# A graph attention layer on one core: one gathered tile in 64 is fetched by plain row DMAs of SyncE and ScalarE

### What does this kernel compute?

```python
h = relu(layernorm(x))                       # (12500, 128)
hp = (h @ W_node.T).reshape(N, 4, 32)
e = (edge_attr @ W_edge.T).reshape(E, 4, 32)
h_src, h_tgt = hp[src], hp[dst]              # the gather by source
att = sum(concatenate([h_src, h_tgt, e], -1) * a, -1)
att = where(att > 0, att, 0.2 * att)
m = maximum(segment_max(att, dst), 0.0)
ex = exp(att - m[dst])
denom = segment_sum(ex, dst) + (E - deg)[:, None] * exp(-m)
h_prime = segment_sum(ex / denom[dst] * h_src, dst)
out = x + h_prime.reshape(N, 128)
```

### What was edited?

In every second super from number 3 on (3, 5, ..., 51; 25 of them) the first tile of the last group is not gathered by GpSimd. Its 128 source numbers are loaded at the start, multiplied by the row size on VectorE, written to DRAM, and read back super by super as byte offsets into one partition. SyncE issues 80 and ScalarE 48 plain DMAs of one row (528 bytes) each, half of them in each of the two supers before; in a super SyncE issues 12, 8, 12 and 8 in the four steps and ScalarE 8, 4, 8 and 4, just ahead of its wait for `ab_log`. `landed` waits for these as well. ScalarE's loop now has four supers in its body instead of one, as SyncE's had before, and the loads of loop bounds are checked. In the diff below, lines of context are cut, and with them hunks that only pass the new array along or allocate its tiles.

```diff
--- before.py
+++ after.py
@@ -67,6 +67,14 @@
 LAST_TILES = -(-(N_EDGES - (GROUPS - 1) * GROUP) // P)
 LAST_LANDED = (GPS - 1) * TILES + LAST_TILES
+HAND_FIRST = 3
+HANDS = (SUPERS - HAND_FIRST + 1) // 2
+HAND_SLOT = GPS - 1
+HALF = P // 2
+SP_PARTS, ACT_PARTS = (12, 8, 12, 8), (8, 4, 8, 4)
+SP_HALF, ACT_HALF = sum(SP_PARTS), sum(ACT_PARTS)
+assert SP_HALF + ACT_HALF == HALF
+ROW_BYTES = 4 * ROW
 NEG = -3.0e38
 EPS = 1e-5
...
@@ -80,11 +88,13 @@
-def load(nc, e, numbers, largest):
+def load(nc, e, numbers, largest, checked=False):
     _, got = nc.values_load_multi_w_load_instructions(
         numbers, engines=[e.engine],
         skip_runtime_bounds_check_because="the tables are clamped to these bounds")
+    if checked:
+        return [nc.s_assert_within(v, 0, most) for v, most in zip(got, largest)]
     return [nc.s_assert_within(v, 0, most, skip_runtime_bounds_check_because="clamped tables")
             for v, most in zip(got, largest)]
...
@@ -104,8 +114,10 @@
-def build(nc, x, x_rows, src_l, dst_l, dst_groups, dst_first, dst_last, edges, w_node, w_edge, a, out):
+def build(nc, x, x_rows, src_l, hand, dst_l, dst_groups, dst_first, dst_last, edges, w_node, w_edge, a, out):
     table = nc.dram_tensor("h_table", (WINDOWS * P, ROW), F32, kind="Internal").ap()
+    table_bytes = table.rearrange("(o r) d -> o (r d)", o=1).bitcast(U8)
+    hand_at = nc.dram_tensor("hand_at", (HANDS, P), I32, kind="Internal").ap()
     terms = nc.dram_tensor("dst_terms", (GROUPS, TERMS, GROUP), BF16, kind="Internal").ap()
     place_terms = nc.dram_tensor("place_terms", (TERMS + 2, P), BF16, kind="Internal").ap()
...
@@ -265,14 +279,18 @@
         d_idx = [sem(f"d_idx{i}") for i in range(RING)]
         d_early = sem("d_early")
+        d_hand_in, d_hand_at, d_hand_offs = (
+            sem(n) for n in ("d_hand_in", "d_hand_at", "d_hand_offs"))
+        d_hand_sp = [sem(f"d_hand_sp{i}") for i in range(2)]
+        d_hand_act = [sem(f"d_hand_act{i}") for i in range(2)]
         d_gath = [sem(f"d_gath{i}") for i in range(RING)]
         n_pe = sem("n_pe")
...
         gathered, = own_sems("SP", "", "gathered")
         n_const, = own_sems("Pool", "", "n_const")
-        (n_flags, n_bits, n_place, n_set, n_stat, n_cen, n_wt, n_var, n_rstd, n_s2, z_cols_done, scan_f,
+        (n_flags, n_bits, n_place, n_hand, n_set, n_stat, n_cen, n_wt, n_var, n_rstd, n_s2, z_cols_done, scan_f,
          scan_b, released) = own_sems(
-            "DVE", "", "n_flags n_bits n_place n_set n_stat n_cen n_wt n_var n_rstd n_s2 z_cols_done scan_f "
+            "DVE", "", "n_flags n_bits n_place n_hand n_set n_stat n_cen n_wt n_var n_rstd n_s2 z_cols_done scan_f "
             "scan_b released")
         n_sqrt, n_relu, n_arow, n_turned, n_last, n_terms, z_ready = own_sems(
...
@@ -309,6 +327,19 @@
             e.sem_inc(passed, 1)
+
+        def rows_by_hand(e, landed_sem, which, first, count):
+
+            offs = load(nc, e, hand_offs[0:1, which, first:first + count],
+                        [WINDOWS * P * ROW_BYTES - ROW_BYTES] * count)
+            slot = (RING - 1, 1)[which] * GPS + HAND_SLOT
+            for k, off in enumerate(offs):
+                e.dma_start(gath[first + k:first + k + 1, slot, 0:ROW].bitcast(U8),
+                            table_bytes[:, bass.ds(off, ROW_BYTES)]).then_inc(landed_sem, 16)
+
+        def hand_tile(i, q):
+
+            return i * 2 + (-1, 0, 0, 1)[q], (1, 0, 0, 1)[q]
         turned_rows = ((bank_rn, 0, 0, GROUP - 1), (bank_p, 1, 0, 512), (bank_s, 1, 512, 511))
...
@@ -429,13 +461,25 @@
             def landed(b, i, q, last_turn):
-                n = LAST_LANDED if last_turn and q == RING - 1 else GPS * TILES
-                less = (EARLY - GPS) * TILES if q == 1 else 0
-                e.wait_ge(d_gath[q], i * (GPS * TILES * 16) + (n - less) * 16)
+                each = GPS * TILES - q % 2
+                n = LAST_LANDED - 1 if last_turn and q == RING - 1 else each
+                less = (EARLY - GPS) * TILES - 1 if q == 1 else 0
+                e.wait_ge(d_gath[q], i * (each * 16) + (n - less) * 16)
+                settle(e)
+                if q == RING - 1 or (q == 1 and not (isinstance(i, int) and i == 0)):
+                    which, tiles = (0, i + 1) if q == RING - 1 else (1, i)
+                    e.wait_ge(d_hand_sp[which], tiles * (2 * SP_HALF * 16))
+                    settle(e)
+                    e.wait_ge(d_hand_act[which], tiles * (2 * ACT_HALF * 16))
                 e.sem_inc(gathered, 1)
                 if not last_turn:
                     e.dma_start(idx[:, q, :], src_l[:, bass.ds(b + RING, 1), :].rearrange(
                         "p o c -> p (o c)")).then_inc(d_idx[q], 16)
+
+            def hand_offsets(tile, which):
+
+                e.dma_start(hand_offs[:, which, :], hand_at[bass.ds(tile, 1), :]
+                            ).then_inc(d_hand_offs, 16)
             def next_edges(b):
...
@@ -472,10 +516,36 @@
                 b = i * RING + q
                 final = last_turn and q == RING - 1
-                walk(nc, e, bounds, b - 1, pair,
-                     (None if final else lambda: next_terms(b, q), None,
-                      None if final else lambda: next_edges(b),
-                      lambda: landed(b, i, q, last_turn)))
+
+                def by_hand(k):
+                    if final:
+                        return
+                    tile, which = hand_tile(i, q)
+                    if k == 0 and q % 2:
+                        wait(e, released, b + 2)
+                        settle(e)
+                        e.wait_ge(d_hand_offs, tile * 16 + 16)
+                        settle(e)
+                    if k == 0 and q % 2 == 0 and not (last_turn and q == RING - 2):
+                        hand_offsets(tile + 1, 1 - which)
+                    rows_by_hand(e, d_hand_sp[which], which,
+                                 (1 - q % 2) * HALF + sum(SP_PARTS[:k]), SP_PARTS[k])
+
+                def step_0():
+                    if not final:
+                        next_terms(b, q)
+                    by_hand(0)
+
+                def step_2():
+                    if not final:
+                        next_edges(b)
+                    by_hand(2)
+
+                def step_3():
+                    landed(b, i, q, last_turn)
+                    by_hand(3)
+
+                walk(nc, e, bounds, b - 1, pair, (step_0, lambda: by_hand(1), step_2, step_3))
                 if not final:
                     next_resets(b)
...
@@ -485,7 +555,11 @@
             wait(e, n_const, N_CONST + 1)
             e.sem_inc(d_out, 32)
+            wait(e, n_hand, 1)
+            e.dma_start(hand_at, hand_rows[:, :]).then_inc(d_hand_at, 16)
             e.wait_ge(d_fill, 16 * CHUNKS)
+            e.wait_ge(d_hand_at, 16)
+            hand_offsets(0, 0)
             for q in range(1, RING):
                 feed(0, q, False)
...
@@ -545,7 +619,9 @@
                         settle(e)
                     last = last_turn and q == RING - 1 and g == GPS - 1
-                    for t in range(LAST_TILES if last else TILES):
+                    by_hand = g == HAND_SLOT and q % 2 == 1 and not (
+                        isinstance(i, int) and i == 0 and q == 1)
+                    for t in range(1 if by_hand else 0, LAST_TILES if last else TILES):
                         if t == TILES // 2 and not (isinstance(i, int) and i == 0):
                             wait(e, s_a, ahead - LEAD + 2)
...
@@ -790,6 +866,10 @@
             chain(e.memset(bounds[:, 0:1], 0))
+            e.wait_ge(d_hand_in, 16)
+            e.tensor_scalar(hand_rows[:, :], hand_rows[:, :], float(ROW_BYTES), None, ALU.mult
+                            ).then_inc(n_hand, 1)
+
             chain(e.memset(live[:, :], 0.0))
             for m in m_run:
...
@@ -1175,6 +1255,8 @@
                     live_s2((w_b, w_c)[q], s + 3)
                     matched(s_2)
+                    if beside[q][2]:
+                        beside[q][2]()
                     factors(s, s_1)
                     widened(1 - q, s, s_2)
...
@@ -1225,13 +1307,30 @@
                 e.copy(onehot[buf][:, :, :], onehot_b[buf][:, :, :]).then_inc(s_of, 1)
-            def beside(b, slot0):
+            def feed(i, q, last_turn):
+                b, slot0 = i * RING + q, q * GPS
+                final = last_turn and q == RING - 1
+
                 def step_3():
                     z_copies(b, slot0)
                     z_maxima(b, slot0)
-                return ((None, None), (lambda: z_places(b, slot0), None), (None, None),
-                        (step_3, None))
+                def by_hand(k):
+                    if final:
+                        return
+                    tile, which = hand_tile(i, q)
+                    if k == 0 and q % 2:
+                        wait(e, released, b + 2)
+                        settle(e)
+                        e.wait_ge(d_hand_offs, tile * 16 + 16)
+                        settle(e)
```

(37 more changed lines are left out.)

### Where does the old version spend its time?

One profiled execution on the slowest core, in us unless ns is written; L12 is line 12 of the kernel. 1 busy time (PEld: TensorE's weight loads), 2 busy tenths in 40 slices (PEclk: granted clock), 3 DMA queues, 4 the chain that ended last, 5 costly groups with the idle time before them and its releaser, 6 DMA issues.

```text
span 2135.9 us, 37087 instructions
## 1 busy us (share of the span) xinstructions
PE 1374.8 (64%) x8347; PEld 1130.8 (53%) x8348; DVE 1561.8 (73%) x4473; ACT 816.6 (38%) x2343; POOL 1582.3 (74%) x1672
## 2 busy tenths in 40 slices
PE   7456677667666566666666566666676575665676
PEld 6345565456555455555555455555455464554555
DVE  8779998676676676676776776776776776776777
ACT  7734445243243243343343343343343333333333
POOL 7777777777777777777777777777777777777771
PEclk9757776656656566656565666666556665565656
DMA  9943333333333333333333333333333333333331
GB/s 268 309 156 96 113 113 115 89 92 110 89 93 108 88 92 108 90 92 107 90 92 108 90 91 108 90 92 107 90 91 108 90 90 108 91 91 107 90 90 30
DMA packets 122508, 228.14 MB, mean 107 GB/s; under 512 B 41332, under 2 KB 81141, under 8 KB 115717
## 3 DMA queue, kind: packets, MB, share of 16 engines
q0 software_dynamic: 53152, 112.28, 20.9%
q1 hardware_dynamic: 67593, 113.48, 15.6%
q10 hardware_dynamic: 1732, 2.05, 0.3%
HBM read 182.00 MB, written 45.68 MB: 107 GB/s over the span
## 4 chain that ended last, share of the span: by engine, by line
POOL 69%; issue 23%; DVE 3%; DMA 1%; PE 1%; POOLq 1%; ACT 1%; SPq 1%; DVEq 0%; ACTq 0%
POOL gath L552 67%; POOL gath L524 2%; DMA resets<-ef 1%; SPq L416 1%; ACT gath L1092 0%; DVE vals L939 0%; POOLq L307 0%; POOLq L311 0%; PE bank_rn L1322 0%; DVE bank_rn L819 0%; DMA ef<-in_edges 0%; DVEq L85 0%; PE bank_p L1379 0%; DMA gath<-in_x_rows,idx 0%; DMA gath<-h_table,idx 0%
## 5 line engine op out<-in xcount | busy, mean ns | idle before, releaser
L552 POOL DMA_INDIRECT gath<-h_table,idx x1621 | 1533.7, 946 | 494.3 <-issue 493.1
L1197 ACT ACTIVATE ab<-ab_log 128x8 f32<-128x8 f32 x209 | 43.6, 208 | 1056.6 <-DVE ab_log L866 1056.6
L1379 PEld LDWEIGHTS bank_p<-vals,onehot 128*128 128x128 f32 x1664 | 377.8, 328 | 88.0 <-DVE vals L939 63.9
L1379 PE MATMUL bank_p<-vals,onehot 128*128 128x137 f32 x1664 | 407.6, 437 | 1.8 <-DVE vals L939 1.8
L1379 PEld LDWEIGHTS bank_w<-vals,onehot 128*128 128x128 f32 x1664 | 305.1, 271 | 98.7 <-DVE vals L939 61.1
L1379 PE MATMUL bank_w<-vals,onehot 128*128 128x137 f32 x1664 | 330.8, 374 | 26.4 <-DVE vals L939 26.3
L1330 PE MATMUL bank_rn<-ident,z_cols 128*16 128x128 f32 x416 | 94.0, 404 | 349.0 <-DVE z_cols L812 348.0
L812 DVE TENSOR_TENSOR z_cols<-bank_rn,gath 128x128 f32<-128x128 f32 x52 | 15.1, 290 | 378.4 <-SPq L435 378.4
L831 DVE SCALAR_TENSOR_TENSOR onehot_bits<-bank_w,tables,zz 128x1024 bf16 (+1 forms) x209 | 268.3, 1284 | 20.5 <-ACT zz L1148 1.2
L1355 PE MATMUL bank_s<-s_live,onehot_bits 128*128 128x24 bf16 x1672 | 80.2, 182 | 296.7 <-ACT onehot_bits L1219 273.1
L1330 PEld LDWEIGHTS bank_rn<-ident,z_cols 128*16 128x16 f32 x416 | 47.0, 123 | 387.3 <-DVE z_cols L812 363.3
(11 more groups left out here) (184 smaller groups left out, 1688.5 us busy)
## 6 DMA issues: line engine op xcount, KB each, us to landing
ef<-in_edges SPq DMA_DIRECT2D x52, 1024.0 KB, 5.3
out_x<-x_all SPq DMA_DIRECT2D x210, 128.0 KB
gath<-h_table,idx POOLq DMA_INDIRECT x1621
x_all<-in_x SPq DMA_DIRECT2D x14, 448.0 KB, 12.4
out_x<-x_all SPq DMA_DIRECT2D x14, 448.0 KB, 15.5
h_table<-gath SPq DMA_DIRECT2D x12, 462.0 KB
resets<-ef SPq DMA_DIRECT2D x8, 416.0 KB
flag_mem<-resets SPq DMA_DIRECT2D x52, 64.0 KB
```

The source lines that it names most:

```text
L552: e.indirect_dma_start(gath[:, q * GPS + g, t * ROW:(t + 1) * ROW], None, table, bass.IndirectOffsetOnAxis(idx[:, q, g * TILES + t:g * TIL ...
L1379: ins = e.matmul(half_p[q], onehot[q][:, t, :], vals[q][:, t, :], start=(t == 0), stop=(t == TILES - 1))
```

### How fast was the old version?

| | before |
|---|---|
| median of 3 runs | 2139.05 us |
| span of the profiled execution | 2135.9 us |
| GpSimd (POOL) busy | 1582.3 us (74%), 1672 instructions |
| VectorE (DVE) busy | 1561.8 us (73%) |
| TensorE (PE) busy | 1374.8 us (64%) |
| ScalarE (ACT) busy | 816.6 us (38%) |
| chain that ended last | POOL 69%, issue 23%, DVE 3% |
| DMA moved | 228.14 MB in 122508 packets, mean 107 GB/s |

### What happened to the run time?

Change in run time: -1.3%.

The changed kernel takes 2110.1 us (median of 4 runs, 2109.96 to 2113.5) where the kernel before, run beside it, takes 2138.99 us (2138.82 to 2139.35): a ratio of 0.9868 with a 95% interval of 0.9855 to 0.9881, or 28.9 us less. The profiled execution is the one of 2113.5 us; its span is 2111.7 us.

What follows compares the result with a forecast made beforehand. The prediction took GpSimd's back-to-back gathers to be the bound: 2139 us, less 31 us for 25 gathers, plus 1 us for the start and bounds checks, gives 2109 us, range 2103 to 2128 us.

Steps and rivals of the forecast that it cites:

- GpSimd's list of gathers sets the end: GpSimd: 25 tiles fewer at 1.25 us each take 31 us off the path that sets the end.
- the tail behind the last gather keeps its length: After the last gather: the tail carries none of the new work, so its length stays the same.
- slack of 8.4 us a super: VectorE's wait for the gather, about 8.4 us in each super, takes up the chain's delay; GpSimd stays the bound.
- the rows' landing ends no wait: Row copies are issued a super or more before they are needed, so their landing should end no wait.
- a row costs 0.5 us with its offsets: Issue on SyncE and ScalarE: about 0.35 us a plain DMA, 0.5 us with register loads and address arithmetic.
- the chain grows by about 4 us a super: ScalarE before ab_log: 20 rows, 10 us, meet roughly 6 us idle; chain perhaps 4 us later by the fourth step.
- an easy fit on SyncE: SyncE's 32 rows before the fourth step take 16 us in over 20 us.
- the start costs 1 us: At the start, offsets going through memory, together with the bounds checks, give back 1 us.
- The way to the other side: ScalarE rows at 0.8 us: 1.6 us over slack, 49 supers, 78 us, about 2217 us; slower by over 0.2%: 0.14.

Runs made afterwards that it cites:

- second trace: The changed kernel run once more, unchanged, to have its trace beside the other runs: 2109.89 us beside 2137.74 us, ratio 0.9874.

### Why the prediction came true, and where its reasons did not

The prediction gave 2109 us (2103 to 2128 us), and 2110.1 us were measured, 28.9 us below the kernel before. The main cause is the one it named: GpSimd's list of gathers sets the end, and it is 25 gathers of 1.25 us shorter, which is 31.2 us. Leaving these 25 tiles out of the kernel before and fetching them by nothing at all took 30.8 us off (27 to 34 us by the interval); adding the 3200 row DMAs to a kernel whose GpSimd still gathers everything cost 1.6 us (between nothing and 4 us). The two make 29.2 us.

Point by point:

- That the tail behind the last gather keeps its length: it is 47.0 us in both traces.
- That the compute chain has slack of 8.4 us a super, read from VectorE's 44 waits for the landed super, and that this takes up whatever the change adds: right. The pace of the compute chain (TensorE, VectorE and ScalarE), seen early in the kernel while the gathers are still ahead of it, went from 30.6 to 36.6 us a super, and the gathers' is 39.3 us. With twice the tiles, all 128 rows of a tile in each super instead of 64, this slack was gone and the kernel took 2790 us.
- That the rows' landing ends no wait, as they are issued early: right. Neither trace of the changed kernel puts a wait down to the landing of one of these rows.
- That a row costs 0.5 us with its offsets: measured 0.336 us from issue to issue on both engines, and with the loads of the offsets 0.41 us on SyncE (4.9 us for 12 rows, from the end of the load before them) or 0.44 us on ScalarE (in a kernel that gives it 76 rows a super). The estimate was a little high.
- That the chain grows by about 4 us a super, and by ScalarE's rows: the wrong engine and the wrong reason, and that the 4 us came near the measured 6 us is luck. With ScalarE's rows alone the pace is 30.8 us, as good as before, so that its 24 rows a super fitted into its idle time entirely; with SyncE's alone it is 36.5 us. The prediction took 32 rows in over 20 us for an easy fit on SyncE, since it is hardly ever busy. What counts is what stands behind the rows: SyncE stands idle until TensorE's products with the edge features are done (7.8 us in one super, 5.7 us in an early one), and the 12 rows of the third step came after that wait and ahead of its word to VectorE that a super's gathers have landed. VectorE waited 3.7 us for the word. Issued ahead of the wait, the same rows leave a pace of 32.5 us. The kernel's time (2109.3 us) does not show this, since both paces are below GpSimd's. Had the slack been under 6 us, this step would have cost the forecast.
- That the start costs 1 us: all that the change adds, the rows included, costs 1.6 us (between nothing and 4 us), so the 1 us is of the right size and no run measures the start by itself. The trace shows a first gather that is 1.1 us later (0.3 us in a second trace), and a wait of GpSimd for a free slot of the ring at about 175 us that was not there before (2.6 us of idle time instead of 0.3 us; 1.3 us in the second trace). It is there in every kernel with SyncE's rows and gone with ScalarE's alone, which fits the chain's first supers having become longer. Later than that no gather waits for the chain by more than its usual 0.3 us.
- The way to the other side, a dearer row on ScalarE at 0.8 us: rows are not that dear, but twice as many do the same, and there the loss was not 78 us but 653 us (591 us with more of the rows on ScalarE). When the issuing engine is the bound, each super takes as long as the path through that engine's rows, offsets and other DMAs and the steps that wait for these: 51 to 52 us on average against 40 us, and not the slack exceeded by a little. The size of the danger was underrated, the condition was not met.

The change gained 1.3%, and no version tried gained much more: the best, with 37 tiles spread evenly, 48 rows a super on each engine, and SyncE's rows of the third step ahead of its wait, takes 2095.8 us, 2.0% below the kernel before (0.9780 to 0.9812). With 60 rows on SyncE and 36 on ScalarE instead, it takes 2266 us.

### What carries over to other kernels?

When one engine's instruction list is the bound, work can be handed to idle sequencers even at a much worse rate (128 DMAs for one gather), but count the receivers' time by what waits behind the new work in program order: a store, a signal, a load. Look for a stretch of the trace where the bound engine is not the bound, and read there how much slower the rest has become; the total hides it until the slack is gone, and then it turns abruptly (12 rows more or fewer a super on SyncE were 170 us). A fallen share in the chain of what ended last is no proof of a new bound: look at how long the waits are by which the chain leaves the old one.

### What did the runs show of the hardware?

A plain DMA of one row of 528 bytes took 0.336 us of a sequencer's time (12 in 4.03 us on SyncE, 8 in 2.68 us on ScalarE), about the 0.35 us that the row of a 1 MB load of `ef` shows: what an issue costs does not depend on its size here. The Trainium skill, "DMA: Bandwidth & Descriptors", under "Anatomy of one DMA — SWDGE (gpsimd) path", gives about 50 ns for the sequencer's dispatch within a DMA's fixed cost; that is for another path, and the interval between issues measured here on SyncE and ScalarE is more than six times that. The same page, in its rules for kernel authors, says that spreading DMAs over engines only saves issue time; the trace agrees on the issue time, as moving 12 rows a super from SyncE to ScalarE turned 2266 us into 2096 us.

TensorE's granted clock was lower where the chain's pace was slower. From 160 to 340 us it was 0.73 in the kernel before, 0.60 in the changed one and 0.72 with ScalarE's rows alone. The same 32 products with the edge features took 3.63 to 4.09 us in that stretch before; in the changed kernel some took 4.17 us, at a granted clock of 0.85, and others 6.83 us, at 0.50, the lower level of 1.2 GHz. Two supers of the changed kernel, with VectorE's next step that needs what TensorE makes behind these products:

```profile
229.81 4.17 PE L1426 MATMUL bank_rn<-w_edge_bd,ef 128*128 128x8 f32 x32
...
233.83 0.37 PE L1459 MATMUL bank_s<-s_live,onehot_bits 128*128 128x24 bf16 x8
...
234.52 0.34 DVE L975 TENSOR_REDUCE s_sum<-bank_s 128x32 f32<-128x192 f32 x1
...
264.82 6.83 PE L1426 MATMUL bank_rn<-w_edge_bd,ef 128*128 128x8 f32 x32
271.51 0.37 PE L1459 MATMUL bank_s<-s_live,onehot_bits 128*128 128x24 bf16 x8
271.91 0.36 DVE L975 TENSOR_REDUCE s_sum<-bank_s 128x32 f32<-128x192 f32 x1 [2.54 <-issue]
```

With the faster products VectorE does not wait and the super takes 34.6 us; with the slower ones it waits 2.54 us, since the matmul that it needs starts behind them at 271.51 us, and the super takes 37.4 us. So of the 6 us by which the chain became slower some 4 us are the late word, and up to 2.8 us more come in those supers whose products run at the lower clock. What decides whether a super's products do is not shown: with twelve of SyncE's rows issued ahead of its wait, and the late word gone, every second super of the early stretch still had products of 6.83 us, yet its supers took 32.1 to 32.4 us with the faster ones and 32.5 to 33.0 us with the slower. Its remaining 1.9 us over the 30.6 us are for the larger part waits of VectorE for TensorE, 1.1 to 2.0 us a super, that the kernel before does not have; why they are there is not shown. The Trainium skill, "TensorE: Matmul & The Clock Gate", Part 1, says that the clock is throttled by default and released by activity; the trace agrees in direction, with 0.73 granted at a pace of 30.6 us and 0.60 at 36.6 us. It costs the kernel next to nothing as long as GpSimd is the bound.
